# Output weights' low part behind the first attended values, and a later start for GpSimd's second angle

### Which function is being tuned?

```python
def xattn(x, context):                      # x: layernormed rows
    q = x @ w_q + b_q; k = context @ w_k + b_k; v = context @ w_v + b_v
    scores = einsum('bqhd,bkhd->bhqk', q, k) / sqrt(32)
    out = einsum('bhqk,bkhd->bqhd', softmax(scores), v)
    return out @ w_o + b_o

def ffn(x):                                 # x: layernormed rows
    real = x @ cos(theta + theta_noise)
    imag = x @ sin(phi + phi_noise)
    return sqrt(real * real + imag * imag)

x = x + xattn(layernorm(x), ctx_768)
x = x + ffn(layernorm(x))
```

### What does the change do?

VectorE takes the low part of the output weights (weights_lo(wo, 1)) in step 0 after the second half of the first tile's attended values instead of ahead of the first half. GpSimd starts the range reduction of angle 4 in step 0 once the first half of the first tile's attended values is split (att_ready), instead of once VectorE has reduced angle 3. ScalarE takes the sines of angles 3 and 4, with the table load behind them, in step 1 after the first four exponentials instead of at the end of step 0.

```diff
@@ GpSimd, step
                 if is_step(s, 0):
-                    pool.wait_ge(dve_angle_step, DVE_ANGLE_STEPS * (DVE_ANGLES.index(3) + 1))
+                    pool.wait_ge(att_ready, 1)
                     reduce_angle(4, angle_part[:])
@@ ScalarE, step
                 if is_step(s, 2):
                     trig(5)
                     trig(6)
+                if is_step(s, 1):
+                    trig(3)
+                    trig(4)
+                    act.preload_act_table_set(EXP_LN_SET)
                 if is_step(s, 1) or is_step(s, 2):
                     transposed_hi(q_tile, xt1, TR1_BANK, tr1_mm, xt1_hi)
...
                 if s.exists:
                     inverse_sums(1)
-                if is_step(s, 0):
-                    for c in (3, 4):
-                        trig(c)
-                    act.preload_act_table_set(EXP_LN_SET)
@@ VectorE, startup_c
                     reduce_angle(3)
                     query_lo(0)
-                    weights_lo(wo, 1)
                     attended_a(0)
...
                     attended_c(1)
                     attended_split(1)
+                    weights_lo(wo, 1)
                     wait(dve, rstd1_ready, t1, 1, 1)
                     wait(dve, tr1_mm, t1, 2, 0)
                     normalise(t1, 0, 0, xn1_ready)
```

### What does the profiler show before the change?

One profiled execution on the slowest core, in us unless ns is written; L12 is line 12 of the kernel. 1 busy time (PEld: TensorE's weight loads), 2 busy tenths in 40 slices (PEclk: granted clock), 3 DMA queues, 4 the chain that ended last, 5 costly groups with the idle time before them and its releaser, 6 DMA issues.

```text
span 1060.4 us, 22950 instructions
## 1 busy us (share of the span) xinstructions
PE 1027.7 (97%) x9168; PEld 800.4 (75%) x9168; DVE 823.7 (78%) x1260; ACT 547.6 (52%) x876; POOL 295.8 (28%) x303
## 2 busy tenths in 40 slices
PE   7968899999999999999999999999999999999997
PEld 4646677778777777877777787777877777777776
DVE  5998887887887788788778778787878788777652
ACT  4644455544455554445555544555554455555442
POOL 5564133311233332123333211333331123331020
PEclk9978999999999999999999999999999999999999
DMA  9100012222222122222221222221222222211011
GB/s 341 66 21 21 21 41 60 72 74 77 79 73 72 49 65 72 76 81 72 67 64 55 74 73 82 75 72 55 57 74 72 79 78 72 60 52 61 22 40 40
DMA packets 57930, 73.09 MB, mean 69 GB/s; under 512 B 16608, under 2 KB 45536, under 8 KB 57824
## 3 DMA queue, kind: packets, MB, share of 16 engines
q1 hardware_dynamic: 57824, 71.63, 22.0%
HBM read 25.96 MB, written 16.78 MB: 40 GB/s over the span
## 4 chain that ended last, share of the span: by engine, by line
PE 92%; DVE 5%; issue 1%; DMA 1%; ACT 1%; POOL 0%; SPq 0%; POOLq 0%
PE bank L983 70%; PE bank L1040 11%; PE bank L1029 7%; PE bank L1059 3%; DVE rowmax L729 1%; DMA xres<-n_L_ffn_theta_noise_dram 1%; PE bank L1098 1%; PE bank L1082 1%; DVE xres L671 0%; DVE xt L758 0%; DVE probs L671 0%; DVE wo L678 0%; DVE rden L791 0%; DVE kt L693 0%; DVE stats L716 0%
## 5 line engine op out<-in xcount | busy, mean ns | idle before, releaser
L983 PE MATMUL bank<-wsin,xt 128*128 128x512 f32 (+1 forms) x780 | 193.9, 399 | 0.3 <-DVE xt L758 0.3
L983 PE MATMUL bank<-xt,wq 128*128 128x256 f32 x1536 | 191.0, 283 | 2.0 <-DVE xt L758 2.0
L983 PE MATMUL bank<-wo,att_t 128*128 128x512 f32 x768 | 190.6, 403 | 0.3 <-DVE att_t L803 0.3
L983 PEld LDWEIGHTS bank<-xt,wq 128*128 128x128 f32 x1536 | 184.4, 189 | 7.2 <-issue 2.9
L428 POOL TENSOR_TENSOR vareps<-meanvar,eps 128x2 f32<-128x2 f32 x64 | 20.8, 325 | 604.7 <-DVE meanvar L710 604.7
L983 PE MATMUL bank<-wcos,xt 128*128 128x512 f32 x768 | 187.8, 399 | 1.5 <-issue 0.8
L983 PEld LDWEIGHTS bank<-wo,att_t 128*128 128x128 f32 x768 | 143.6, 190 | 37.3 <-issue 0.8
L983 PEld LDWEIGHTS bank<-wcos,xt 128*128 128x128 f32 x768 | 141.7, 188 | 36.7 <-issue 1.2
L983 PEld LDWEIGHTS bank<-wsin,xt 128*128 128x128 f32 x780 | 140.3, 188 | 31.7 <-issue 0.5
L729 DVE TENSOR_REDUCE rowmax<-bank 128x16 f32<-128x2048 f32 x64 | 145.5, 2273 | 15.2 <-PE bank L1059 15.2
L524 ACT ACTIVATE probs<-bank 128x512 f32<-128x512 f32 x256 | 131.5, 600 | 21.6 <-PE bank L1029 21.6
(11 more groups left out here) (125 smaller groups left out, 1281.0 us busy)
## 6 DMA issues: line engine op xcount, KB each, us to landing
xn<-angles SPq DMA_DIRECT2D x880, 32.0 KB, 1.8
xres<-in_x_dram SPq DMA_DIRECT2D x32, 512.0 KB, 3.6
out_dram<-xres SPq DMA_DIRECT2D x31, 512.0 KB, 2.9
probs<-in_L_xattn_w_q_dram SPq DMA_DIRECT2D x1, 1024.0 KB, 9.0
probs<-in_ctx_dram SPq DMA_DIRECT2D x1, 768.0 KB, 4.5
v_sb<-in_L_xattn_w_k_dram SPq DMA_DIRECT2D x1, 768.0 KB, 6.4
xres<-in_L_ffn_theta_dram SPq DMA_DIRECT2D x2, 256.0 KB, 7.4
xres<-n_L_ffn_theta_noise_dram SPq DMA_DIRECT2D x2, 256.0 KB, 7.6
```

Source lines behind the costliest of these rows:

```text
L983: last = pe.matmul(out_, left(a, f), right(b, f), start=(f == 0 and n == 0), stop=(f == FT - 1 and n == 2))
```

### How long did it take before?

| | |
|---|---|
| time, median of 3 runs | 1061.71 us (1060.08 to 1061.88) |
| profiled execution | 1062.45 us, span 1060.4 us |
| TensorE matmul busy | 1027.7 us (97%) |
| VectorE busy | 823.7 us (78%) |
| ScalarE busy | 547.6 us (52%) |
| GpSimd busy | 295.8 us (28%) |
| chain that ended last | PE 92%, DVE 5%, issue 1%, DMA 1%, ACT 1% |

### What did the forecast say?

Behind the start-up (about 49 to 72 us, chain of waits through VectorE) one long TensorE chain was taken to bound the kernel. 4.3 - 2.6 - 0.8 = 0.9 us gained gave 1060.8 us, range 1058.9 to 1062.3.

### Faster or slower?

The kernel needs nearly the same time, 0.24% more.

The changed kernel takes 1064.84 us (1062.93 to 1065.39, 9 runs) against 1061.88 us (1060.08 to 1063.87, 9 runs) of the kernel before on the same chip: ratio 1.0024, 95% interval 1.0015 to 1.0033, so slower by about 2.5 us. Its profiled execution took 1064.37 us, with a span of 1062.3 us. The runs of one kernel lie in groups some 2 us apart (on the chip of the experiments the kernel before has 16 runs from 1060.03 to 1060.91 us and 13 from 1062.17 to 1063.68 us), so kernels are compared here by the ratio, which is taken over all runs, and not by the quotient of two medians.

The account below looks back on a forecast made before the run.

Parts of the forecast that it names:

- The step that failed: From the first output projection to the end: one long TensorE chain, so its gain or loss arrives unchanged.
- The sum: Start-up, up to the first output projection: 4.3 - 2.6 - 0.8 = 0.9 us gained, between 0 and 2.
- Up to the second row maximum: VectorE's start-up chain: some 4.3 us ahead at the second maximum.
- the moved weights: VectorE, directly ahead of the projection: the output weights' low part gives back 2 x 1.28 = 2.6 us.
- the 0.8 us set aside for GpSimd in the second half: VectorE ahead of the projection: 0.8 us charged in the sum for later-started GpSimd, estimated at 0 to 1.7 us.
- Contention with GpSimd: Second half and moved weights, ahead of the projection: GpSimd, about 7 us later, costs 0 to 1.7 us more.
- ScalarE's inverse sums: Start-up: done at 52.44 us, so the attended values can start 2.4 us earlier than 54.84 us.
- TensorE's 3.5 us wait: Start-up: TensorE's 3.5 us of waiting for the attended values goes.
- the sines cost nothing: ScalarE: its two sines fall into time in which it waits for transposes, costing nothing.
- The rival for a slower end: GpSimd blocking VectorE ahead of the projection, input tile loaded too late: some 3 us lost, 1064.0 us; slower 0.10.

### Why was the prediction wrong?

**The main cause.** GpSimd's second angle starts 6.8 us later (55.56 instead of 48.80 us), and with it GpSimd's two bias additions and one noise addition end at 75.28 instead of 69.07 us. They then lie beside VectorE's two normalisations and its next angle. Those took 9.29 instead of 4.35 us, so the next tile's transposed rows came late, and TensorE waited 2.68 us ahead of the first attention product of step 1. With the bias additions of that stretch narrowed to 2 columns and all else of the change left in, VectorE took 5.34 us, that wait was gone, and the kernel was 0.16% faster than the one before instead of 0.24% slower. With GpSimd's start alone put back the loss went as well (ratio 1.0004, 0.9995 to 1.0014); with the weights' low part alone put back it stayed (1.0041, 1.0028 to 1.0054).

**The step that failed** is the one that let whatever the first output projection gains arrive unchanged at the end. The sum stopped at the start of the projection, and there it was too cautious: measured from the start of ScalarE's high part of the output weights, which the change doesn't touch, the projection starts after 19.45 us instead of 22.30 us (68.51 - 49.06, 71.69 - 49.39), 2.85 us earlier where 0.9 us was forecast. Up to the second row maximum VectorE was 4.7 us ahead (4.3 forecast), the moved weights took back 2.36 us (2.6 forecast), and the 0.8 us set aside for GpSimd in the second half were not lost. But VectorE's next pieces behind the projection set TensorE's next wait, which the sum put at nothing, and they had little room. The chain, term by term: -2.85 us up to the projection; the first half of the projection +0.78 (5.49 against 4.71); its transposes +0.14; the new wait +2.68; the attention product +1.36 (3.22 against 1.86); the scores +0.33. The sum is +2.44 us, and the measured change is about +2.5 us. The +0.78 was at nothing in the prediction as well: TensorE now waits 2.23 us for the moved weights directly ahead of the projection (0.34 us before), and over the profiles of all six kernels its first half took 4.37 and 4.71 us behind a wait of at most 0.34 us and 4.89 to 5.49 us behind one of 1.8 to 3.0 us.

**Contention with GpSimd was seen, but put in the wrong place.** The prediction charged 0 to 1.7 us of it to the attended values and the moved weights ahead of the projection. There it was small: the second step of the second half took 1.38 us (0.68 alone), and the two halves of the weights 1.22 us each, where they take 1.21 us with no work of GpSimd beside them. It cost 9.29 - 4.35 = 4.9 us on the pieces behind the projection. The additions that are pushed back were not followed to the work that they would meet.

**What was right.** The attended values did start as soon as ScalarE's inverse sums were done, TensorE's 3.5 us wait for them fell to 0.2 us, and the sines cost nothing. The rival for a slower end named two causes, GpSimd in VectorE's way and a late load of input tile 3. The first is the mechanism, though behind the projection and not ahead of it; the load had landed 5.8 us before it was needed. That its 3 us lost come near the measured 2.5 us is luck: ahead of the projection nothing was lost.

**How little of the gain is there without the late angle.** With the weights' move alone the kernel is as fast as before within the noise (ratio 1.0000, 0.9990 to 1.0010). Its trace is 0.6 us shorter between the high part of the weights and the queries of step 1 (33.09 against 33.70 us), which the runs can't tell from nothing: the projection starts 1.32 us earlier, and its first half takes 0.70 us longer behind TensorE's wait. In that run GpSimd's additions met the second half's split, which took 1.66 us (0.69 us in the changed kernel), and then came the 2.4 us of weights. From 49 to 74 us VectorE is busy almost throughout, so GpSimd's work lies beside VectorE's nearly wherever it is put. The change moved it from one part of VectorE's chain to another.

**The whole difference is made before 86 us.** From the start of the queries of step 1 to the end, the spans of all six profiled kernels agree within 0.2 us (1060.4 - 83.09 = 977.3 before, 1062.3 - 85.19 = 977.1 after).

### What carries over to other kernels?

When work of a side engine is started later, follow everything that is queued behind it on that engine to the operations of the busy engine that it will then overlap, at least one wait further than the point that the change aims at. A start-up gain counts only from the next wait that it brings forward: ask what that wait depends on, and how much slack it has. If GpSimd must overlap VectorE, the durations below suggest putting its additions beside VectorE's reductions out of PSUM, or the statistics, and not beside short operations from SBUF to SBUF; no run here tried that order.

### What did the runs show of the hardware?

**VectorE's short operations pay by the operation when GpSimd runs beside them.** A normalisation took 1.50 us beside GpSimd's additions where two of them take 1.00 us without, and the 0.43 us of one operation on the angles (L668) became 1.38 to 1.40 us; each seems to wait for most of one addition of GpSimd (1.27 us). VectorE's statistics took 1.28 us for two with GpSimd's angle beside them (at 55.39 us in the changed kernel) and without (at 77.66 us), and the row maxima out of PSUM 2.28 to 2.29 us, in the kernel before with the additions beside them. It can go the other way: the weights' low part kept its 1.22 us for each half, and GpSimd's short operation beside it (L430) took 1.57 us, where it took 0.71 us with VectorE idle (the changed kernel with the weights' low part alone put back in front). The Trainium skill, SBUF — State Buffer, section "Who interferes with whom", says that the two engines share one pair of ports as an exclusive lock, which VectorE needs in a two-port mode, or with two SBUF inputs while GpSimd reads SBUF, and not for its other operations, and that whichever comes second waits. The trace agrees in which operations were stretched (0.43 to 1.38 us) and which not (1.28 us). The lock itself no run here isolates.

**Behind a wait the clock cost time again.** Behind TensorE's wait of 2.68 us the granted clock was 0.58 from 81 to 85 us, so most of this stretch ran at the lower of the two levels, 1.2 and 2.4 GHz, where it had been 1.00 before the change. With the weights' low part alone put back in front the wait was 4.45 us and the clock 0.57; in the three other profiles, which have no wait there, it was 1.00. The 1.69 us more of the attention product and the scores come with it. The stretch before and after, in this order (us, busy times of PE, PEld, DVE, ACT, POOL, granted clock, DMA):

```profile
81.00:85.00 4.00, 4.00 (x68) 3.28 (x60) 3.66 (x9) 2.97 (x6) 1.58 (x3) 1.00 0.40 129
```

```profile
81.00:85.00 4.00, 4.00 (x60) 2.53 (x52) 3.40 (x7) 1.21 (x2) 3.35 (x4) 0.58 0.05 13
```

**The very first queries, which no kernel here changes, came in two lengths.** The 48 products took 5.9 us in the profiles in which TensorE had waited 0.4 to 1.8 us ahead of them, and 8.1 and 8.4 us in the two in which it had waited 4.0 and 3.6 us (the changed kernel with GpSimd's start put back, and the kernel before with the weights' move alone), with a granted clock of 0.50 from 24 to 28 us where the others had 1.00. In those two everything behind stood 1.7 to 2.1 us later, before the change acts, so absolute times in their traces are not compared with the others here, only durations.
